# A row of inverse sums broadcast from DRAM instead of SBUF, and two constant fills moved ahead, in a block of FFN, attention and FFN

### What does this kernel compute?

```python
x = x + 0.5 * ffn(layernorm(x))       # 2 shared experts, 8 routed ones, top 2, hidden size 512, exact gelu
x = x + attn(layernorm(x))
x = x + 0.5 * ffn(layernorm(x))       # the same weights again

def attn(x):                          # 16 heads of 64, causal over 2048 tokens
    kv = (x @ w_kv_down) @ w_kv_up    # rank 128
    k, v = kv[..., :HD], kv[..., HD:]
    q = x @ w_q
    att = softmax(where(causal, (q @ k.T) * 64 ** -0.5, -inf))
    return (att @ v) @ w_out
```

### What does the change do?

The row of inverse sums lies in DRAM (two rows of 512, one for each parity of the unit) and no longer in partition 96 of `raw`. The gather of a unit's 64 x 8 reciprocals becomes a store there, and the broadcast to 64 partitions reads it from there. GpSimd's fills of head A's constant rows come ahead of the reciprocal deviations of the second norm, behind a wait for the first-layer products of experts 0 to 3 of the last group, and no longer behind these deviations and the transposes back.

```diff
-        inv_row = raw[96:97, :, :]
...
+        inv_row = nc.dram_tensor("inv_row", [2, BANK], F32).ap()
...
-                sp.dma_start(inv_row[:, u % 2, :], inv_sums[:, u % 2, :]).then_inc(inv_gathered, 16)
+                sp.dma_start(inv_row[u % 2].rearrange("(p c) -> p c", p=DH), inv_sums[:, u % 2, :])\
+                  .then_inc(inv_gathered, 16)
                 sp.wait_ge(inv_gathered, 16 * unit + 16)
-                sp.dma_start(inv_all[u % 2][:], inv_row[:, u % 2:u % 2 + 1, :].broadcast_to([1, DH, BANK]))\
+                sp.dma_start(inv_all[u % 2][:], inv_row[u % 2:u % 2 + 1, :].broadcast_to([DH, BANK]))\
                   .then_inc(inv_spread, 16)
...
             def row_surroundings_A():
-                pool.wait_ge(rstd_ready, 2 * GROUPS)
                 pool.memset(k_rows["A"][DH:DH + 3, :].bitcast(F32), -1.0).then_inc(constant_parts, 1)
                 pool.memset(q_rows["A"][DH:DH + 3, :].bitcast(F32), 0.0).then_inc(constant_parts, 1)
                 pool.wait_ge(constant_parts, 2)
...
+            pool.wait_ge(h_mm, ((GROUPS - 1) * ALL + T // HID) * HT)
+            row_surroundings_A()
             rstd(1)
             pool.wait_ge(ffn_mm, GROUPS)
-            row_surroundings_A()
             pool.memset(yT[:], 0.0).then_inc(yT_cleared, 1)
```

### What did one profiled run look like?

How to read it: one execution, slowest core, us unless ns; L and a number is a source line. 1 busy time by engine, 2 the same in 40 slices (tenths; PEclk the granted TensorE clock), 3 DMA queues, 4 the chain that set the end, 5 groups by cost and what they waited for, 6 DMA issues and landing times.

```text
span 1590.4 us, 22898 instructions
## 1 busy us (share of the span) xinstructions
PE 1487.8 (94%) x6972; PEld 1050.1 (66%) x6972; DVE 1237.5 (78%) x2221; ACT 1169.4 (74%) x2302; POOL 275.0 (17%) x233
## 2 busy tenths in 40 slices
PE   8999996899989999999999998998999986999998
PEld 6788884566656656656666665665665654788886
DVE  7977776687977887889788788797788866877776
ACT  5888883378678676786776867867777673888886
POOL 4400002432031030220211203203103021500000
PEclk8999998799999999999999999999999997999999
DMA  2411110132431432424324324243143332311111
GB/s 89 134 34 40 46 38 0 32 36 8 37 42 8 38 31 22 37 14 39 35 14 39 18 29 44 9 37 42 8 38 18 30 37 27 88 41 40 36 36 46
DMA packets 47941, 57.17 MB, mean 36 GB/s; under 512 B 14864, under 2 KB 30914, under 8 KB 45762
## 3 DMA queue, kind: packets, MB, share of 16 engines
q1 hardware_dynamic: 47840, 55.95, 26.8%
HBM read 28.94 MB, written 1.18 MB: 19 GB/s over the span
## 4 chain that ended last, share of the span: by engine, by line
PE 74%; DMA 9%; DVE 7%; issue 5%; ACT 4%; SPq 1%; POOL 0%; DVEq 0%; ACTq 0%; POOLq 0%
PE bank L1194 7%; DMA sums<-raw 7%; PE bank L1121 6%; PE bank L1171 6%; PE bank L1196 6%; PE bank L1195 6%; PE bank L1172 6%; PE bank L1031 5%; PE bank L978 5%; PE bank L1033 5%; PE bank L1032 5%; PE bank L979 5%; PE bank L980 5%; PE bank L1093 4%; PE bank L1098 2%
## 5 line engine op out<-in xcount | busy, mean ns | idle before, releaser
L651 ACT ACTIVATE hbuf<-bank 128x512 f32<-128x512 f32 (+3 forms) x640 | 342.5, 535 | 252.8 <-PE bank L1172 110.3
L904 DVE TENSOR_TENSOR w_hi<-hbuf,w_hi 128x512 fp32r<-128x512 f32 (+3 forms) x640 | 424.9, 665 | 100.2 <-ACT w_hi L653 57.5
L840 DVE TENSOR_REDUCE max_part<-bank 128x1 f32<-128x512 f32 (+3 forms) x640 | 378.5, 602 | 67.6 <-PE bank L1124 39.8
L653 ACT ACTIVATE w_hi<-bank 128x512 fp32r<-128x512 f32 (+3 forms) x640 | 340.2, 532 | 0.0
L573 ACT ACTIVATE hbuf<-bank,b1T 128x512 f32<-128x512 f32 x320 | 225.0, 703 | 57.8 <-PE bank L980 47.5
L1194 PE MATMUL bank<-w_hi,w_lo 128*65 128x512 f32 (+1 forms) x320 | 130.1, 407 | 30.9 <-DVE w_hi L904 29.3
L798 DVE TENSOR_TENSOR q_rows_B<-hbuf,q_cross_B 128x512 fp32r<-128x512 f32 x160 | 115.3, 728 | 52.3 <-ACT q_cross_B L575 51.8
L798 DVE TENSOR_TENSOR k_rows_B<-hbuf,k_cross_B 128x512 fp32r<-128x512 f32 x160 | 115.0, 729 | 44.5 <-ACT k_cross_B L575 44.4
L1121 PE MATMUL bank<-w_lo,w_hi 65*128 65x512 f32 (+2 forms) x320 | 138.9, 448 | 1.1 <-DVE max_part L840 0.5
L1171 PE MATMUL bank<-w_hi,w_lo 67*128 67x512 f32 (+1 forms) x320 | 128.0, 400 | 9.7 <-ACT w_hi L653 6.1
L1194 PE MATMUL bank<-w_hi,v_B 128*65 128x512 f32 (+1 forms) x320 | 124.7, 390 | 12.6 <-DVE w_hi L904 12.5
(11 more groups left out here) (155 smaller groups left out, 2863.6 us busy)
## 6 DMA issues: line engine op xcount, KB each, us to landing
qk_stage<-w_rows SPq DMA_DIRECT2D x64, 256.0 KB, 3.2
qk_stage<-in_L_ffn_W SPq DMA_DIRECT2D x28, 256.0 KB, 2.9
xnT_lo<-w_lo SPq DMA_DIRECT2D x8, 512.0 KB, 8.4
xnT_hi<-w_hi SPq DMA_DIRECT2D x8, 512.0 KB, 10.0
w_lo<-raw SPq DMA_DIRECT2D x32, 128.0 KB, 6.3
k_cross_B<-k_rows_B SPq DMA_DIRECT2D x8, 512.0 KB, 6.2
q_cross_B<-q_rows_B SPq DMA_DIRECT2D x8, 512.0 KB, 7.9
gate<-raw SPq DMA_DIRECT2D x32, 128.0 KB, 6.4
```

Of the source, the lines that this page charges most:

```text
L651: act.activation(prob[:, n % 2, 0:width], bank[n % 2][:, 0:width], ACT.Exp, scale=SCALE)
L653: act.activation(prob_hi[:, n % 4, 0:width], bank[n % 2][:, 0:width], ACT.Exp, scale=SCALE)\
L840: dve.reduce_max(max_part[:, i, part:part + 1], bank[ring[c % len(ring)]][:, 0:width], axis=AX.X)\
L904: dve.tensor_tensor(prob_lo[:, n % 2, 0:width], prob[:, n % 2, 0:width], prob_hi[:, n % 4, 0:width].bitcast(F32), ALU.subtract).then_inc(p ...
```

### What were the times without the change?

| | before |
|---|---|
| median of three runs | 1593.92 us (1592.99 to 1599.79) |
| profiled execution, own time | 1592.22 us |
| span of its profile | 1590.4 us |
| mean granted TensorE clock | 0.97 |
| TensorE matmuls busy | 1487.8 us (94%) |
| VectorE busy | 1237.5 us (78%) |
| ScalarE busy | 1169.4 us (74%) |
| GpSimd busy | 275.0 us (17%) |
| DMA queue q1, share of 16 engines | 26.8% |
| chain that ended last | PE 74%, DMA 9%, DVE 7%, issue 5%, ACT 4% |
| of that chain, `sums<-raw` transfers | 7% |

### What happened to the run time?

Change in run time: -2.5%.

The changed kernel takes 1554.79 us (median of four runs, 1553.86 to 1555.48), against 1594.89 us of the kernel before on the same chips. The ratio is 0.9746, with a 95% interval of 0.9731 to 0.976: 40.1 us are gone. The profiled execution has a span of 1552.5 us, 37.9 us less than before.

What follows compares the result with a forecast made beforehand. In the attention TensorE was taken as nearly always busy, idle mainly when VectorE, held by late sums, hands over probabilities late. Terms 20 + 3 + 6 = 29 us off 1593.9 gave 1565 us, range 1554 to 1581.

Steps and rivals of the forecast that it cites:

- The queue is free some 3.5 us sooner, with the broadcast at 2.5 to 3 us: In each attention unit, the inverse broadcast from DRAM takes 2.5 to 3 us, not 6.4 us, freeing the queue 3.5 us sooner.
- The store to DRAM costs nothing: In each attention unit, the store may land a little later than the gather; six steps before normalisation should hide it.
- The feared 6 us for 64 pieces of 32 bytes: Slower case: the store to DRAM takes about 6 us, normalisation waits in every unit, about 1610 us; slower has chance 0.03.
- The attention gives 20 us: Attention pairs: 8 x (0.89 + 2.29) = 25 us of TensorE's idle time, 20 counted because other waits take some up.
- Both waits for sums in a pair of heads end: In each pair of heads, both VectorE waits for sums should end; they idled TensorE 0.89 and 2.29 us in the second.
- After the last pair, where nothing hides the broadcast, 3 us of a wait of 4.6 us go: After the last attention pair, the faster broadcast takes some 3 us off VectorE's exposed wait of 4.6 us.
- The fills give 6 us at the end of the first FFN: End of first FFN: earlier GpSimd fills let TensorE's transposes start up to 7 us sooner, 6 counted for later row waits.

### Why the direction was right and the attention's share too small

**The main cause.** The change saves 40.1 us (1554.79 against 1594.89 us), and the row in DRAM alone saves 33.7 us of them. The old broadcast, which spreads a unit's row of inverse sums over 64 partitions, read 128 KB out of one SBUF partition at 27 to 31 GB/s. It held the queue for 4.2 to 4.8 us, and the sums of the next unit, 2 KB that VectorE waits for in its program order, landed behind it: in the second pair of heads they landed 6.0 us after their issue, and after the change 2.4 us. Out of DRAM the same bytes are through in about 1.4 us. The old broadcast in the kernel before, and the new one (8 us in 40 slices each, busy tenths of the 16 engines and GB/s):

```profile
DMA  0010066999939369939369559015000000000000
GB/s 0 0 41 0 0 41 31 51 31 51 31 10 41 10 20 51 31 10 41 10 20 51 20 20 41 0 10 113 0 0 0 0 0 0 0 0 0 0 0 0
```

```profile
DMA  0000000100000001354500000000000000000000
GB/s 0 0 0 0 0 0 5 6 0 0 0 0 0 0 41 61 154 184 154 164 20 0 0 0 0 0 0 0 0 0 0 0 0 0 0 0 0 0 0 0
```

That the slow transfer ahead of the sums is the main cause, and not the earlier row, is shown by the kernel in which the row came from DRAM and an unused broadcast out of one partition went behind it: it took 1605.31 us, 10.8 us more than the kernel before, so all of the gain was lost, with the row itself as early as in the changed kernel. With the same number of unused bytes read from two, four or 64 partitions instead of one it took 1560.88 us in one run. That the sums are held up at their own source is unlikely: with the row read from partitions 72 and 104, and the sums from partition 64 as ever, the waits for sums were still 41.7 us, while partitions 64, 72, 80 and 88 read together ran at 72 to 113 GB/s. Whether the sums wait for their place in the queue or for the engines that both transfers share was not told apart; both end when the slow transfer ends. VectorE's waits on this path go with the time (waits from the one profiled execution, times as medians):

| kernel | waits for sums, us | waits for the row, us | time, us |
|---|---|---|---|
| before | 33.1 | 10.8 | 1594.53 |
| fills earlier alone | 33.5 | 10.7 | 1587.29 |
| row in DRAM alone | 10.0 | 1.5 | 1560.83 |
| both (the change) | 9.0 | 1.2 | 1554.79 |
| the change and an unused broadcast out of one partition | 57.1 | 1.0 | 1605.31 |
| the change and unused bytes out of two, four or 64 partitions | 15.7 | 1.0 | 1560.88 (one run) |
| row in two partitions, 72 and 104 | 41.7 | 34.6 | 1618.23 |

Between the change and each other kernel with the earlier fills, and between the two kernels without them, the sum of the waits and the time differ by the same amount to within 3 us. From before to the change the waits fall by 33.7 us. Of these the last one for the row (4.63 us, now 1.19 us) is off the path, as shown below, which leaves 30.3 us beside 31.2 us saved in the attention: 24.1 us of waits for sums, and 6.2 us for the row itself.

The measured 1554.79 us lies just inside the forecast of 1554 to 1581 us, at its lower end.

Point by point:

- **The queue is free some 3.5 us sooner, with the broadcast at 2.5 to 3 us.** Right: 2.8 us from issue to landing where it was 6.4 us. The prediction took this from the broadcasts of the FFN out of DRAM, which move twice as much in 3.2 us.
- **The store to DRAM costs nothing.** Right: 1.7 us from issue to landing, as the gather in SBUF. The feared 6 us for 64 pieces of 32 bytes, the one way to a slower kernel that the prediction named, did not come.
- **The attention gives 20 us.** This is the term that was mis-sized: it gave 31.2 us. The prediction found 3.2 us of TensorE's idle time in the second pair of heads, took it eight times (25 us) and then struck off 5 us for waits that might take it up again. Little of it was: over pairs two to seven, from the reciprocal at 451.08 us to that at 1215.91 us, 764.8 us became 746.7 us, 3.0 us less in each pair, though 0.53 us of TensorE's idle time stays at the second place of the second pair. And the last pair was not like the second. Before, its second half waited 3.87 us for sums and three times for the row:

```profile
1284.02 0.19 DVE L864 RECIPROCAL inv_sums<-sums 64x8 f32<-64x8 f32 x1 [3.87 <-DMA sums<-raw]
...
1292.37 0.69 DVE L873 TENSOR_TENSOR hbuf<-raw,w_lo 64x512 f32<-64x512 f32 x1 [1.81 <-DMA w_lo<-raw]
...
1302.59 0.69 DVE L873 TENSOR_TENSOR hbuf<-raw,gate 64x512 f32<-64x512 f32 x1 [0.33 <-DMA gate<-raw]
...
1319.53 0.68 DVE L873 TENSOR_TENSOR hbuf<-raw,w_lo 64x512 f32<-64x512 f32 x1 [0.95 <-DMA w_lo<-raw]
```

  From the reciprocal of head B's first unit to the last reciprocal it took 53.8 us (1275.50 to 1329.33) and now takes 47.5 us (1244.93 to 1292.43): 6.3 us that the second pair does not show. Inside the attention the waits for the row itself were 6.2 us in all, and the prediction left them out.
- **Both waits for sums in a pair of heads end.** Only the first did. Ahead of the second, the sums still queue behind two copies of a head's rows, and VectorE waits 1.2 to 1.4 us there: these are nearly all of the 9.0 us that are left.
- **After the last pair, where nothing hides the broadcast, 3 us of a wait of 4.6 us go.** Wrong, it was nothing: from the last reciprocal to the last addition of a projected group both kernels take 11.70 us. The row is there 3.4 us sooner, and VectorE multiplies at 1297.29 us, but the output projection stands in TensorE's program behind 24 small gate products, 5.13 us together, which began at 1297.06 us; it starts at 1302.04 us. Before the change, too, the row was there in time: VectorE multiplied at 1337.62 us, and the projection, behind the same products, started at 1338.94 us. With 16 of the 24 put behind the projection the interval was 8.29 us. The wait that ended last there was TensorE's own order, and the wait of 4.6 us in VectorE's list had its slack behind it. The kernel before, and then the one after:

```profile
1333.96 5.13 PE L991 MATMUL bank<-rw_sb,xnT 128*128 128x8 f32 x24
1337.62 0.69 DVE L873 TENSOR_TENSOR hbuf<-raw,gate 64x512 f32<-64x512 f32 x1 [4.63 <-DMA gate<-raw]
1338.94 2.05 PE L1208 MATMUL bank<-hbuf,wo_pair 128*128 128x512 f32 x2
```

```profile
1297.06 5.13 PE L992 MATMUL bank<-rw_sb,xnT 128*128 128x8 f32 x24
1297.29 0.69 DVE L874 TENSOR_TENSOR hbuf<-raw,gate 64x512 f32<-64x512 f32 x1 [1.19 <-DMA gate<-inv_row]
1302.04 2.05 PE L1209 MATMUL bank<-hbuf,wo_pair 128*128 128x512 f32 x2
```

- **The fills give 6 us at the end of the first FFN.** Near: the trace shows 5.1 us, and the fills alone saved 7.2 us, with an interval of 4.8 to 10.5 us (0.997 to 0.9934 of 1594.53 us). The transposes of the second group start 7.4 us sooner (261.89 against 269.28 us), 0.6 us of which had come earlier, but 1.7 us are lost again, and not to later groups of rows as the prediction had it. TensorE now works through 262 to 269 us at half the clock, and all of the 1.7 us goes in one place: the same four projections take 3.57 us from the first start to the next transpose (265.37 to 268.94 us) where they took 1.82 us (272.80 to 274.62 us).

```profile
272.80 1.12 PE L1093 MATMUL bank<-xn,wpair 128*128 128x512 f32 x2 [0.69 <-ACT xn L624]
273.76 1.02 PE L1093 MATMUL bank<-xnT,wpair 128*128 128x512 f32 x2
```

```profile
265.37 2.07 PE L1094 MATMUL bank<-xn,wpair 128*128 128x512 f32 x2 [0.69 <-ACT xn L625]
267.23 1.91 PE L1094 MATMUL bank<-xnT,wpair 128*128 128x512 f32 x2
```

  The stretches (PE busy first, PEclk third from the end) of the kernel before, and then of the one after:

```profile
262.00:269.20 7.20, 0.00 (x0) 0.00 (x0) 7.00 (x20) 0.00 (x0) 5.11 (x4) 0.50 0.00 0
269.20:272.00 2.80, 2.72 (x6) 1.25 (x6) 0.29 (x3) 0.60 (x1) 1.86 (x2) 0.50 0.00 0
272.00:276.00 4.00, 3.31 (x11) 1.45 (x10) 0.00 (x0) 2.64 (x6) 0.00 (x0) 1.00 0.00 0
```

```profile
262.00:265.00 3.00, 2.68 (x6) 1.10 (x6) 2.80 (x15) 0.88 (x2) 1.19 (x2) 0.50 0.00 0
265.00:269.00 4.00, 3.63 (x5) 1.46 (x6) 2.33 (x5) 1.38 (x3) 1.60 (x1) 0.50 0.00 0
269.00:272.00 3.00, 2.31 (x9) 1.25 (x8) 0.00 (x0) 2.15 (x4) 0.00 (x0) 0.89 0.00 0
```

  Before, TensorE idled at that place, and the granted clock was back at 2.4 GHz less than 3 us after it had begun to work again. After, it began at 261.89 us and had to do some 7 us of its work at 1.2 GHz.

The sum came out 11 us short (29 predicted, 40.1 measured), and it would have been further off had the terms for the end (3 us too much) and for the fills (0.9 us) not made up for some of the 11.2 us that the attention's term lacked. In the traces the attention gave 31.2 us, the end nothing and the fills 5.1 us; another 1.6 us lie before the transposes (0.6 us) and after the last addition (1.0 us), and I put them down to scatter (the transposes started between 257.97 and 260.13 us in the six kernels with the earlier fills, and at 259.37 us in both without); that makes the 37.9 us between the two spans. The 2.2 us from there to the 40.1 us between the medians are within the scatter of single executions.

### What carries over to other kernels?

Look at what stands on the queue ahead of a small transfer that an engine waits for: a list of waits names the small transfer, and the cause is the slow one before it. A row that has to go to many partitions is read from DRAM, or from source partitions that stand apart (8 apart ran fast here, 32 apart did not), and not from one partition or from neighbours. Before a wait is counted as gain, look in the program order of the next engine for what it does in the meantime; and read the last round of a loop as well as an early one.

### What did the runs show of the hardware?

- A DMA that reads 2 KB rows out of SBUF runs at a rate that depends on where the source partitions lie: 20 to 31 GB/s in most slices for partitions 64 to 67 (one partition alone gives 27 to 31 GB/s), and 72 to 113 GB/s for 64, 72, 80 and 88, both with about a quarter of the 16 engines busy. Partitions 64 with 68 gave 41 to 62 GB/s in most slices with an eighth of the engines busy. Partitions 72 and 104 together gave no higher rate than one, some 28 GB/s: each half of 64 KB, issued 0.6 us apart, landed after 5.2 us, against 6.4 us for 128 KB out of one.
- While one partition is read, the DMA engines count as 30% to 90% busy in most slices at 27 to 31 GB/s. With the source in DRAM the queue's share of the whole span was half (13.8% against 26.8%) for the same packets. A high busy share of a queue can thus be time spent on one slow source.
- A store of 64 pieces of 32 bytes into DRAM, and a load that follows it from there, were no slower than within SBUF: 1.7 us from issue to landing for the store, as for the gather in SBUF, and 2.8 us for the load against 6.4 us.
